# Values of a group from seven token tiles instead of eight, keys spread straight from PSUM, x in ordered parts

**Trace summary.** The page is one execution under the profiler, slowest core; times in us unless marked ns, Lnnn a source line. Parts: engine busy times, 40 slices in busy tenths (PEclk is TensorE's granted clock), DMA queues, the critical chain, the costliest instruction groups (busy, mean ns, idle before and its releaser), DMA issues.

```text
span 313.2 us, 8099 instructions
## 1 busy us (share of the span) xinstructions
PE 292.8 (93%) x3377; PEld 248.1 (79%) x3377; DVE 152.5 (49%) x306; ACT 155.3 (50%) x321; POOL 94.9 (30%) x118
## 2 busy tenths in 40 slices
PE   7999999799999999999999999999887687999993
PEld 3778988579988887998888898889865466787782
DVE  3660799900244340114444031444968998566565
ACT  3575776331257753046764205775554656634341
POOL 6010447700036620014641001662342345310111
PEclk9999999979999999999999999999999999999999
DMA  6991000340000150000033000002000000000011
GB/s 186 247 321 48 3 2 3 101 170 2 0 2 2 69 203 0 2 0 2 2 124 148 0 2 2 2 2 70 0 2 0 2 2 3 0 2 2 0 66 52
DMA packets 8927, 14.47 MB, mean 46 GB/s; under 512 B 3008, under 2 KB 6592, under 8 KB 8896
## 3 DMA queue, kind: packets, MB, share of 16 engines
q1 hardware_dynamic: 8896, 14.00, 13.5%
HBM read 13.08 MB, written 0.92 MB: 45 GB/s over the span
## 4 chain that ended last, share of the span: by engine, by line
PE 69%; DVE 16%; ACT 4%; issue 3%; POOL 3%; DMA 2%; SPq 1%; POOLq 0%; ACTq 0%; DVEq 0%
PE b_vo L953 28%; PE b_qk L953 20%; DVE k L722 4%; PE b_z L1023 4%; PE b_st L1008 4%; PE b_z L953 3%; PE b_st L953 2%; DMA xraw<-xT 2%; DVE mx L868 2%; DVE raw L875 2%; PE b_st L989 2%; DVE rs L857 1%; PE b_st L1219 1%; PE b_vo L1274 1%; POOL raw L382 1%
## 5 line engine op out<-in xcount | busy, mean ns | idle before, releaser
L325 POOL TENSOR_TENSOR w_l<-raw,w_h 128x256 fp32r<-128x256 f32 (+1 forms) x50 | 47.8, 964 | 92.8 <-ACT w_h L407 92.4
L953 PE MATMUL b_qk<-xt_h,w_h 128*128 128x448 f32 x128 | 48.4, 378 | 0.9 <-DVE xt_l L787 0.9
L953 PE MATMUL b_qk<-xt_h,w_l 128*128 128x448 f32 x128 | 46.9, 367 | 0.0
L953 PE MATMUL b_qk<-xt_l,w_h 128*128 128x448 f32 x128 | 46.9, 367 | 0.0
L684 DVE TENSOR_REDUCE mx<-b_st 120x8 f32<-120x448 f32 x16 | 9.9, 622 | 58.7 <-PE b_st L1008 58.7
L422 ACT COPY qT<-b_qk 128x448 f32<-128x448 f32 x32 | 17.2, 538 | 38.4 <-PE b_qk L953 37.5
L709 DVE TENSOR_TENSOR acc<-b_vo,acc 128x512 f32<-128x512 f32 (+1 forms) x16 | 10.0, 624 | 51.5 <-PE b_vo L953 51.5
L953 PE MATMUL b_vo<-w_h,z_h 128*128 128x256 f32 x112 | 31.6, 283 | 0.3 <-POOL w_l L325 0.3
L318 POOL TENSOR_TENSOR probn<-prob,rinv 120x448 f32<-120x448 f32 x16 | 15.2, 952 | 53.4 <-DVE rinv L696 53.4
L953 PE MATMUL b_vo<-w_l,z_h 128*128 128x256 f32 x112 | 31.3, 280 | 0.0
L953 PE MATMUL b_vo<-w_h,z_l 128*128 128x256 f32 x112 | 31.3, 280 | 0.0
(11 more groups left out here) (165 smaller groups left out, 638.9 us busy)
## 6 DMA issues: line engine op xcount, KB each, us to landing
raw<-weights SPq DMA_DIRECT2D x18, 512.0 KB, 4.0
xraw<-xT SPq DMA_DIRECT2D x2, 448.0 KB, 4.9
acc<-x SPq DMA_DIRECT2D x1, 896.0 KB, 6.0
raw<-weights SPq DMA_DIRECT2D x2, 384.0 KB, 8.0
out<-acc SPq DMA_DIRECT2D x3, 256.0 KB, 2.2
ctx_raw<-ctxT SPq DMA_DIRECT2D x2, 238.0 KB, 8.2
raw<-weights SPq DMA_DIRECT2D x2, 128.0 KB, 3.2
av<-wk SPq DMA_DIRECT2D x1, 128.0 KB, 6.3
```

The source lines that it names most:

```text
L325: pool.tensor_tensor(cols(w_l), cols(raw), cols(w_h).bitcast(F32), ALU.subtract).then_inc(w_lo[m], 1)
L953: last = pe.matmul(out_, a, b, start=(start and n == 0), stop=(stop and n == len(steps) - 1), **kw)
```

**Old kernel.**

| what | before |
| --- | --- |
| time, median of three runs | 315.8 us (315.03 to 318.35) |
| the profiled execution's own time | 315.39 us |
| its span in the profile | 313.2 us |
| PE busy | 292.8 us, 93% |
| DVE busy | 152.5 us, 49% |
| ACT busy | 155.3 us, 50% |
| POOL busy | 94.9 us, 30% |
| chain that ended last, by engine | PE 69%, DVE 16%, ACT 4% |

**Task.**

```python
q = einsum('bsd,hed->bhse', x, W_Q); k, v likewise
pattern = softmax(where(causal, -1e9, q @ k.T * scale))
x = layernorm(x + einsum('bhse,hde->bsd', pattern @ v, W_O))
k, v = split(latent_kv @ Wkv_expand.T)
x = layernorm(x + softmax(masked(q2 @ k.T)) @ v @ Wout.T)
x = layernorm(x + sum_k alpha_k * U_k V_k x)
```

**Change tried.** The 8 spare rows of each slot in tiles 0 to 6 (14 slots) now hold the 112 tokens of the last two sequences, copied there by POOL. So seven tiles of 128 rows give all values. The 14 pieces of 8 rows that belong to tile 7 are moved there by 14 DMAs from SBUF to SBUF for each group, issued from the queue of the weight loads as tiles are evicted; the product with the values waits for them before its last pair, once a group. The keys are multiplied by DVE straight from PSUM, without ACT's copy; two of the four results come behind the first values (head 0), one each behind heads 1 and 2. The clearing of v2 moves from the end of the first group to head 0 in POOL's order. At the start x comes in three transfers instead of two (the first half of the sequences in two parts by depth), the first query weights come on ACT's queue, weights and x lie so that rows are longer, and the first head's matmuls go part by part.

```diff
 PAIRS = NB // 2
+VT = PAIRS - 1
+PAD = SLOT - S
 HALF = N // 2
...
         w_l = sb("w_l", [P, 4, W], F32R)
-        xraw = sb("xraw", [P, KD, NB, S])
+        xraw = sb("xraw", [P, 2, KD, HALF])
         xt_h = sb("xt_h", [P, KD, NB, SLOT], F32R)
...
             i = i if isinstance(i, slice) else slice(i, i + 1)
-            return lambda t: t[:, m, :].rearrange("p (k n) -> p k n", k=KD)[:, :, i.start * E:i.stop * E]
+            return lambda t: t[:, m, i.start * D:i.stop * D]
+        def x_landed(c, k):
+            return d_xT[k if c == 0 else 2], 16
+        def x_of(t, c, k):
+            return t[:, k, c * NB // 2:(c + 1) * NB // 2, 0:S]
+        def x_raw(c, k):
+            return xraw[:, c, k, :].rearrange("p (b s) -> p b s", s=S)
...
-            return (range(0), range(0, 2), range(2, 3), range(3, 4))[i]
+            return (range(0, 2), range(2, 3), range(3, 4), range(0))[i]
...
-        def staged(n):
-            return flat(xraw)[:, n * HALF:(n + 1) * HALF]
+        def pads(t):
+            return t[:, :, 0:2 * VT, S:SLOT]
+        def pad_tokens():
+            return xraw[:, 1, :, (VT - 1) * S:].rearrange("p k (j q) -> p k j q", q=PAD)
...
-            first = [qk_cols(m, slice(0, 1))(raw) for m in (Q_, K_)]
             rest = [qk_cols(m, slice(1, G))(raw) for m in (Q_, K_)]
-            cols = [weights[0, m].rearrange("p (k n) -> p k n", k=KD) for m in (Q_, K_)]
-            xT_k = xT.rearrange("(k p) b s -> p k b s", p=P)
-            sp.dma_start(first[Q_], cols[Q_][:, :, 0:E]).then_inc(d_first[Q_], 16)
-            sp.dma_start(xraw[:, :, 0:NB // 2, :], xT_k[:, :, 0:NB // 2, :]).then_inc(d_xT[0], 16)
-            sp.dma_start(first[K_], cols[K_][:, :, 0:E]).then_inc(d_first[K_], 16)
-            sp.dma_start(xraw[:, :, NB // 2:, :], xT_k[:, :, NB // 2:, :]).then_inc(d_xT[1], 16)
+            sp.dma_start(xraw[:, 0, 0, :], xT[:, 0, 0, :]).then_inc(d_xT[0], 16)
+            sp.dma_start(qk_cols(K_, 0)(raw), weights[0, K_, :, 0:D]).then_inc(d_first[K_], 16)
+            sp.dma_start(xraw[:, 0, 1, :], xT[:, 0, 1, :]).then_inc(d_xT[1], 16)
+            sp.dma_start(xraw[:, 1], xT[:, 1]).then_inc(d_xT[2], 16)
             sp.dma_start(raw[:, V_, :], weights[0, V_]).then_inc(d_w[V_], 16)
             for m in (Q_, K_):
-                sp.dma_start(rest[m], cols[m][:, :, E:G * E]).then_inc(d_w[m], 16)
+                sp.dma_start(rest[m], weights[0, m, :, D:G * D]).then_inc(d_w[m], 16)
             for r in range(2):
...
                 for m in range(4):
+                    if m == O_:
+                        for j in range(2 * VT):
+                            if j % 2 == 0:
+                                sp.wait_ge(v_evac, g * VT - (VT - 1 - j // 2))
+                            at = SLOT * (j // VT) + PAD * (j % VT)
+                            rows = SLOT * (j % 2) + S
+                            sp.dma_start(v[at:at + PAD, VT, :], v[rows:rows + PAD, j // 2, :]).then_inc(v_moved, 16)
                     units = G if m in (Q_, K_) else 2
...
         def _(pool):
-            for t in (xt_h, xt_l):
-                pool.memset(t[:, :, :, S:SLOT].bitcast(F32), 0.0).then_inc(zeroed, 1)
             pool.memset(ident[:], 0.0).then_inc(consts, 1)
...
             pool.wait_ge(consts, 14)
+            pool.wait_ge(d_xT[2], 16)
+            pool.tensor_copy(pads(xt_h), pad_tokens()).then_inc(pad_hi, 1)
+            pool.wait_ge(pad_hi, 1)
+            pool.tensor_tensor(pads(xt_l), pad_tokens(), pads(xt_h).bitcast(F32), ALU.subtract).then_inc(pad_lo, 1)
...
                         norm(s, i == 0)
+                        if i == 0:
+                            pool.wait_ge(ctx_lo, 3)
+                            pool.memset(v2[:], 0.0).then_inc(v2_zeroed, 1)
+                            pool.wait_ge(v2_zeroed, 1)
                     if i == 2:
-                        pool.wait_ge(v_ready, (g + 1) * PAIRS)
+                        pool.wait_ge(v_ready, (g + 1) * VT)
                         for h in range(2):
...
             group(0, first=True)
-            pool.memset(v2[:], 0.0).then_inc(v2_zeroed, 1)
-            pool.wait_ge(v2_zeroed, 1)
             with pool.Fori(1, NG) as g:
...
-            split_first(Q_)
-            for c in range(2):
-                act.wait_ge(d_xT[c], 16)
-                b = slice(c * NB // 2, (c + 1) * NB // 2)
-                act.copy(xt_h[:, 0, b, 0:S], xraw[:, 0, b]).then_inc(x_hi_act, 1)
-                if c == 0:
-                    split_first(K_)
+            act.dma_start(qk_cols(Q_, 0)(raw), weights[0, Q_, :, 0:D]).then_inc(d_first[Q_], 16)
+            for m in (Q_, K_):
+                split_first(m)
+            for c, k in ((0, 1), (1, 0)):
+                act.wait_ge(*x_landed(c, k))
+                act.copy(x_of(xt_h, c, k), x_raw(c, k)).then_inc(x_hi_act, 1)
...
-            def stage_keys(n):
-                act.wait_ge(keys_ready, n + 1)
-                act.wait_ge(x_lo, 4)
-                act.copy(staged(n), b_vo[n % 2][:, 0:HALF]).then_inc(keys_staged, 1)
...
                         if n == 2 and i == 2:
-                            act.wait_ge(v_ready, (g + 1) * PAIRS)
+                            act.wait_ge(v_ready, (g + 1) * VT)
                             split_hi(V_, half(V_, 0), w_landed(V_, g + 1))
...
                             split_hi(O_, half(O_, 0), w_landed(O_, g))
-                        if first and n in (1, 3) and n // 2 < len(ctx_uses(i)):
-                            stage_keys(ctx_uses(i)[n // 2])
                     if begin:
...
                     if i == 0:
-                        for j in range(PAIRS):
-                            act.wait_ge(v_ready, g * PAIRS + j + 1)
-                            act.copy(v[0:ROWS, j, :], b_vo[j % 2][0:ROWS, :]).then_inc(v_evac, 1)
+                        for j in range(VT):
+                            act.wait_ge(v_ready, g * VT + j + 1)
+                            act.copy(v[:, j, :], b_vo[(j + 1) % 2][:]).then_inc(v_evac, 1)
...
-            def batches(c):
-                return slice(c * NB // 2, (c + 1) * NB // 2)
-            def split_x_hi(c):
-                dve.wait_ge(d_xT[c], 16)
-                dve.tensor_copy(xt_h[:, 1, batches(c), 0:S], xraw[:, 1, batches(c)]).then_inc(x_hi_dve, 1)
-            def split_x_lo(c):
-                for k, done in ((0, x_hi_act), (1, x_hi_dve)):
-                    dve.wait_ge(done, c + 1)
-                    dve.tensor_tensor(xt_l[:, k, batches(c), 0:S], xraw[:, k, batches(c)],
-                                      xt_h[:, k, batches(c), 0:S].bitcast(F32), ALU.subtract).then_inc(x_lo, 1)
+            def split_x_hi(c, k):
+                dve.wait_ge(*x_landed(c, k))
+                dve.tensor_copy(x_of(xt_h, c, k), x_raw(c, k)).then_inc(x_hi_dve, 1)
+            def split_x_lo(c, k):
+                dve.wait_ge((x_hi_dve, x_hi_act)[c ^ k], c + 1)
+                dve.tensor_tensor(x_of(xt_l, c, k), x_raw(c, k), x_of(xt_h, c, k).bitcast(F32),
+                                  ALU.subtract).then_inc(x_lo, 1)
             dve.memset(still[:], 0.0).then_inc(still_zero, 1)
+            split_x_hi(0, 0)
             split_lo(Q_, qk_cols(Q_, 0), 1)
-            split_x_hi(0)
-            split_x_lo(0)
+            split_x_lo(0, 0)
             split_lo(K_, qk_cols(K_, 0), 1)
-            split_x_hi(1)
-            split_x_lo(1)
+            split_x_lo(0, 1)
+            split_x_hi(1, 1)
+            split_x_lo(1, 0)
+            split_x_lo(1, 1)
             for h in range(2):
...
                 g, c = n % GP, n // GP
-                dve.wait_ge(keys_staged, n + 1)
+                dve.wait_ge(keys_ready, n + 1)
+                keys = b_vo[n % 2][:, 0:HALF].rearrange("p (b m) -> p b m", m=S)
                 for h in range(HG):
-                    dve.tensor_scalar(k2[:, g, 8 * c:8 * c + 8, h, :],
-                                      staged(n).rearrange("p (b m) -> p b m", m=S), hmask[:, h:h + 1], None,
+                    dve.tensor_scalar(k2[:, g, 8 * c:8 * c + 8, h, :], keys, hmask[:, h:h + 1], None,
                                       ALU.mult).then_inc(keys_spread, 1)
...
                     if first:
-                        if i == 1:
+                        if begin:
                             dve.wait_ge(consts, 14)
...
-            dve.wait_ge(zeroed, 2)
             group(0, first=True)
...
-            def qk(s, i, first=False, between=lambda c: None):
+            def qk_weights(m, i):
+                return (qk_cols(m, i)(t).rearrange("p (k n) -> p k n", k=KD) for t in (w_h, w_l))
+            def qk_first():
+                for c in range(2):
+                    batches = slice(c * NB // 2, (c + 1) * NB // 2)
+                    for k in range(KD):
+                        for m in (Q_, K_):
+                            wh, wl = qk_weights(m, 0)
+                            bank = b_qk[m][:, 0:HALF]
+                            if c == 0 and k == 0:
```

(89 more changed lines are left out.)

**Effect.** Change in run time: -3.3%.

The kernel after takes 304.47 us (median, 303.49 to 305.07) where the kernel before took 315.86: a ratio of 0.9668, 95% interval 0.9623 to 0.9713. The forecast was 305.5 us. Run twice more beside the experiments it took 304.43 and 304.98 us (0.9691 both times, intervals 0.9661 to 0.9722 and 0.9652 to 0.9730).

What follows compares the result with a forecast made beforehand. PE was taken to bound the kernel through self-attention, except in the first group, held up by DVE. Gains of 5.7 + 4.3 + 0.7 = 10.7 us gave 305.1; with 0.5 us allowed for moves, 305.5 us, 8 in 10 between 302.5 and 309.5.

Steps and rivals of the forecast that it cites:

- Values: Self-attention values on PE: one tile of 1.43 us fewer in each of four groups, 5.7 us off the path.
- The key spreads on DVE: First group: 16 key spreads crowded on DVE cost 5.1 us; moving half and dropping ACT's copies returns 4.3.
- the excess of 5.1 us: First group: 49.2 us taken against 44.1 us needed by its matmuls, put down to the key spreads on DVE.
- the moved clearing: Head 0: clearing v2 there may hold DVE, one reason to count only 4.3 of 5.1 us back.
- Reading PSUM is no faster: Key spreads on DVE: no speedup from reading PSUM, one reason to count only 4.3 of 5.1 us back.
- The start: Kernel start: longer rows and one issue less ahead of the second half of x give perhaps 0.7 us.
- The moves: First group: 14 issues at about 0.55 us, 7.7 us of queue, landed near 31 us; 0.5 us allowed.
- The case for slower: Every group's moves 3 us late, POOL's clearing keeping DVE behind: 12 us of waits, 317 us; chance of slower 0.03.

Runs made afterwards that it cites:

- the run with two small waits taken away: Kernel after, with DVE instead of ACT casting half the first value weights and the first two key results made in head 1: 304.36 us, ratio 0.9685.

**Why the prediction was right in its sum and wrong in one cause.**

The main cause of the outcome: PE, which bounds self-attention, has one of eight value tiles fewer in each of four groups (with that alone the kernel took 308.94 instead of 315.37 us, ratio 0.9823), and POOL's clearing of v2 no longer holds the last key spreads (DVE's 16 products of the keys with the mask of heads; with the clearing alone moved to head 0 the kernel took 311.54 us, ratio 0.9884). Both together, without the rest of the change, took 305.07 us (ratio 0.9702); the whole change 304.47 (ratio 0.9668 to 315.86).

Point by point:

- **Values: one tile of 1.43 us fewer in four groups, 5.7 us forecast.** Right; measured alone 1.77% of 315.4, or 5.6 us (interval 3.8 to 7.4). The profiles before and after put it a little higher: 1.5 us in the first group (9.88 instead of 11.41 us) and 1.7 in a later one. With the tiles alone, part of the first group's share did not come through: the wait behind it at the second group grew from 2.2 to 2.7 us.
- **The key spreads on DVE: 5.1 us too long in the first group, 4.3 of them to come back by moving half of the spreads.** The size was near (3.7 us measured by the clearing alone, 1.16% of 315.4), but by luck, for the reading behind it was wrong in three steps. First, the excess of 5.1 us was placed inside the first group by a row of the chain that was taken for the start of the second group's values; it is the third tile of those values. The first group had no excess (43.9 us, and its matmuls need 44.1). The loss in the profile was 2.2 us of waiting behind the second tile and about 1.5 us of half clock after it, the latter not thought of at all. Second, the cause was not that 16 spreads were crowded into three heads. Moving no spread but only POOL's clearing gave 3.7 us and took PE's wait away, and reading PSUM without moving the spreads gave nothing: 314.85 us, since the bank was then held until DVE had read it and PE waited 2.5 us for it. Third, the moved clearing was counted as a cost (it may hold DVE in head 0), while its move was the gain.
- **"Reading PSUM is no faster".** Wrong as a rule for this place. From SBUF a spread took 0.44 to 4.92 us, by what POOL was doing; from PSUM 0.67 to 0.68 us whatever POOL did. It is slower than the shortest and faster than the mean of 1.08. In the kernel after it was not needed for the time, though: with the copy and the SBUF spread put back in the new places it took 304.76 us.
- **The start: longer rows and one transfer's issue less ahead of x, 0.7 us forecast.** First values began at 13.54 us before, and at 12.22, 12.99 and 12.86 in three profiles after, so 0.6 to 1.3 us earlier. Alone it did not show in the time (314.65 us, ratio 0.9979, interval 0.9942 to 1.0015).
- **The moves (14 small DMAs a group, ending just when the first product needs them), 0.5 us allowed.** Right in the allowance: the product of head 0 waited 0.2 to 0.3 us for the last of them and no later group waited. One issue was priced too low: 0.62 to 0.76 us instead of 0.55, so 14 took 9.9 us instead of 7.7. They still ended at 29.4 us, near the 29 forecast, because the weight loads ahead of them began at 17.39 us instead of 18.71. The room is small: with all moves issued behind the last eviction the wait was 2.8 us, and the time 308.39.
- **The case for slower: moves 3 us late in every group and DVE as far behind as before, 317 us.** Neither happened. Later groups have the projection and a head's queries between the eviction and the last pair, about 16.5 us in the profile after, and even the late moves cost only the first group. The price of this case was also added up too low: 305.1 and 12 us of waits make 317, without the 4.3 us of the spreads that would then be lost too, which make it 321.

**What to carry to other kernels.**

Before a stall is put down to too much work on an engine, look at the shortest and the longest duration of one and the same instruction (0.44 and 4.92 us here) and at what the neighbour does beside the longest; a clearing that nobody waits for was worth 3.7 us by its place alone. A row of a merged chain can begin in the middle of a stage: count its instructions (120 where its like has 132) before a stage is measured by it. Taking a copy out of a path makes the consumer of the copied bank the one who frees it, so shorten that path together with the place of the reader.

**What the runs showed of the hardware.**

**A DVE instruction that takes one SBUF tensor and a scalar per partition was held while POOL worked.** The 128x448 spread took 0.44 us with POOL idle and up to 4.92 us beside a weight split and, right behind it, a clearing of 3.51 us. The same product with two SBUF tensors took 0.61 us beside the clearing, which only writes, and 1.1 to 1.7 us beside splits, which read. Read from PSUM it took 0.67 to 0.68 us in all cases. POOL was slowed as well: four splits in a row took 3.91 us beside spreads from PSUM, 4.4 to 4.6 us beside spreads with a scalar, and 5.49 us beside those with two SBUF tensors. The Trainium skill, SBUF — State Buffer, section Who interferes with whom, says that DVE's two-port modes and GpSimd exclude each other for a whole instruction, and that a DVE instruction with two SBUF inputs contends only with a GpSimd instruction that reads SBUF; the trace agrees with both (4.92, 0.61 and 1.69 us), though it does not print the mode of an instruction. The Trainium skill, VectorE: DVE Perf Modes, section Why PSUM operands drop a tier, says that a PSUM operand in fp32 leaves one element per cycle; the trace agrees (0.67 against 0.44 us).

**TensorE's clock fell to its lower level, 1.2 GHz, behind some waits of 2 to 3 us and not behind others.** After PE had stood idle for 2.2 us (kernel before), 2.3 us (the new start alone), 2.5 us (keys from PSUM alone) and 2.8 us (moves late), the granted clock was 0.50 for 3 us or so; after 2.7 us (seven tiles alone) it stayed at 1.00. What decides it, no run here shows. In the profile of the kernel before the half clock added about 1.5 us to a wait of 2.2. It need not come in every execution: of 47 executions of the kernel before, the 12 with a mean granted clock of 0.997 or more took 312.56 to 314.23 us (median 313.5), the 35 with a lower one 313.75 to 317.31 (median 315.3). Where in an execution the clock fell is known for the profiled one alone.

**Small DMAs from SBUF to SBUF cost the issuing queue 0.62 to 0.76 us each,** one behind the other: 14 of 16 KB took 9.9 us from the first issue to the end of the last. In the run with two small waits taken away, the last landed 2.0 us after its issue. In the kernel after the first was issued at 19.50 us, before the last tile was evicted, and PE waited at most 0.3 us for the last; issued from 23.46 us on, they made PE wait 2.8 us.
